# Half of the key-stacking transfers begun by ScalarE's queue instead of SyncE's

**Profiler page.** The page is one execution under the profiler, slowest core; times in us unless marked ns, Lnnn a source line. Parts: engine busy times, 40 slices in busy tenths (PEclk is TensorE's granted clock), DMA queues, the critical chain, the costliest instruction groups (busy, mean ns, idle before and its releaser), DMA issues. The chain is left out here.

```text
span 3212.2 us, 43650 instructions
## 1 busy us (share of the span) xinstructions
PE 2817.8 (88%) x16116; PEld 1270.7 (40%) x16146; DVE 1893.9 (59%) x2255; ACT 1324.3 (41%) x1770; POOL 667.2 (21%) x323
## 2 busy tenths in 40 slices
PE   7799999999974566799999989989989989999989
PEld 4344444444431212344344434434334334334334
DVE  4668777776864245366466467466456556556542
ACT  3233332333322136346336436436526525625621
POOL 0300000000000035134124214305304404403400
PEclk9899999999986656899999999999999999999989
DMA  4544434444454310322432242252252252142222
GB/s 171 164 152 157 157 121 160 157 130 147 146 162 148 88 49 1 101 90 73 121 110 73 98 133 68 90 139 73 86 145 73 73 152 79 60 138 80 69 83 91
DMA packets 181424, 353.92 MB, mean 110 GB/s; under 512 B 46576, under 2 KB 104048, under 8 KB 174960
## 3 DMA queue, kind: packets, MB, share of 16 engines
q1 hardware_dynamic: 181232, 351.41, 35.2%
HBM read 280.05 MB, written 54.53 MB: 104 GB/s over the span
## 5 line engine op out<-in xcount | busy, mean ns | idle before, releaser
L1386 PE MATMUL ps_f<-f_hi,wring 128*128 128x512 f16 x2048 | 661.3, 384 | 38.9 <-DVE f_lo L1796 24.1
L1287 POOL TENSOR_TENSOR split_p<-prob,split_p 128x1024 f16<-128x1024 f32 x256 | 546.4, 2135 | 705.0 <-ACT split_p L1538 705.0
L1725 DVE TENSOR_REDUCE q_max<-ps_s 128x1 f32<-128x512 f32 x512 | 346.7, 681 | 194.9 <-PE ps_s L1394 193.3
L1529 ACT ACTIVATE prob<-ps_t 128x512 f32<-128x512 f32 x512 | 300.2, 593 | 291.0 <-PE ps_t L1411 286.6
L432 PE MATMUL ps_u<-h_hi,up_hi 128*128 128x512 f16 x1024 | 392.4, 383 | 10.5 <-DVE h_lo L646 10.5
L1386 PE MATMUL ps_f<-f_lo,wring 128*128 128x512 f16 x1024 | 392.6, 383 | 0.0
L433 PE MATMUL ps_u<-h_lo,up_hi 128*128 128x512 f16 x1024 | 392.3, 383 | 0.0
L434 PE MATMUL ps_u<-h_hi,up_lo 128*128 128x512 f16 x1024 | 391.6, 382 | 0.0
L1386 PE MATMUL ps_f<-g_hi,wring 128*128 128x512 f16 x1024 | 325.4, 379 | 0.0
L1386 PEld LDWEIGHTS ps_f<-f_hi,wring 128*128 128x128 f16 x2048 | 201.5, 98 | 306.0 <-issue 41.7
L585 ACT ACTIVATE gelu<-ps_u 128x512 f32<-128x512 f32 x128 | 76.3, 596 | 562.9 <-PE ps_u L434 562.9
(11 more groups left out here) (207 smaller groups left out, 4384.3 us busy)
## 6 DMA issues: line engine op xcount, KB each, us to landing
ring<-in_hyper SPq DMA_DIRECT2D x128, 512.0 KB, 4.2
wring<-split_gh SPq DMA_DIRECT2D x128, 512.0 KB, 3.3
wring<-split_attn SPq DMA_DIRECT2D x64, 512.0 KB, 4.2
wring<-split_out SPq DMA_DIRECT2D x64, 512.0 KB, 3.9
qs<-split_p SPq DMA_DIRECT2D x96, 128.0 KB, 4.4
ks<-split_p SPq DMA_DIRECT2D x96, 128.0 KB, 2.8
x_next<-in_x SPq DMA_DIRECT2D x8, 1024.0 KB, 6.8
ring<-in_up SPq DMA_DIRECT2D x16, 512.0 KB, 4.2
```

The costliest lines, as they stand in the source:

```text
L1287: nc.gpsimd.tensor_tensor(p_lo[:, kbi % 2, two, :], prob[:, two, :], p_hi[:, kbi % 2, two, :], ALU.subtract).then_inc(p_lo_done, 1)
L1386: mm = nc.tensor.matmul(ps_f[:, bank, :], lo if term == 2 else hi, r_lo if term == 1 else r_hi, start=(q == 0), stop=(q == count - 1))
L1529: nc.scalar.activation(prob[:, r, :], ps, ACT.Exp, scale=SCORE_SCALE)\
L1725: nc.vector.tensor_reduce(q_max[:, gp % 2, qb, r:r + 1], ps, AX.X, ALU.max)\
```

**Old kernel.**

| | before |
|---|---|
| median of 3 runs | 3214.72 us |
| profiled execution | 3214.26 us, span 3212.2 us |
| mean granted TensorE clock | 0.942 |
| TensorE busy | 2817.8 us (88%) |
| VectorE busy | 1893.9 us (59%) |
| ScalarE busy | 1324.3 us (41%) |
| DMA queue of SyncE | 351.41 MB, 35.2% of 16 engines |
| key-stacking transfers | 96, 128 KB each, 2.8 us from issue to landing (median) |

**Task.**

```python
x = _L0_cond_ref(...)   # gated feed-forward, quantised down projection
x = _L1_cond_ref(...)   # adapter with weights made from the condition
x = _L2_cond_ref(...)   # layer norm with a conditioned bias
# _L3_cond_ref:
q = split(x @ W_q.T)
k = split(x @ W_k.T)
v = split(x @ W_v.T)
attn = softmax(scale * einsum('bnqd,bnkd->bnqk', q, k), axis=-1)
o = einsum('bnqk,bnkd->bnqd', attn, v)
x = x + a_alpha * (o @ W_o.T)
return x + f_alpha * _swiglu(_ada_rmsnorm(x, ...), gate_w, hidden_w, out_w, out_b)
```

**Change tried.** SyncE now begins the key transfers of the first two of the four row groups (j = 0, 1), for each of the three parts; ScalarE begins those of j = 2, 3, after its last instruction of the boundary, having waited for the same banks. The queries stay with SyncE. Sizes, sources and targets of all 24 transfers are as they were, and TensorE waits for the same count.

```diff
                     dst = (qs, ks)[part]
                     for r, src in enumerate((0, 1, 0) if part == 0 else (0, 0, 1)):
-                        for j in range(HG):
+                        for j in range(HG if part == 0 else HG // 2):
                             sp.dma_start(dst[DH * r:DH * r + DH, j:NH:HG, :],
                                          halves[DH * j:DH * j + DH, 2 * part + src, :, :]).then_inc(stack_in, 16)
...
+                def stack_keys(b):
+
+                    wait_all_emptied(act, b, [("k", gg) for gg in range(4)])
+                    for r, src in enumerate((0, 0, 1)):
+                        for j in range(HG // 2, HG):
+                            act.dma_start(ks[DH * r:DH * r + DH, j:NH:HG, :],
+                                          halves[DH * j:DH * j + DH, 2 + src, :, :]).then_inc(stack_in, 16)
+
...
                 for name in "vqk":
                     for gg in range(4):
                         project_high(None, name, gg)
+                stack_keys(None)
...
                         if not last:
                             project_high(b, "k", c)
                         f_high(b, c)
+                    if not last:
+                        stack_keys(b)
```

**Effect.** New time over old: 1.0067, so slower.

The changed kernel takes 3236.03 us (median of 4 runs, 3234.3 to 3237.13) beside 3214.07 us for the kernel before (4 runs, 3210.95 to 3217.46): a ratio of 1.0067, 95% interval 1.0051 to 1.0083, so 22 us slower. Its profiled execution took 3237.13 us, span 3235.1 us.

The account below looks back on a forecast made before the run. TensorE's wait for the keys (28.2 us in all) was taken as bounded by full DMA engines, not issuing. Earlier xa and raw loads would add net 1 us at each of seven boundaries, 7 us: 3222 us, range 3192 to 3238 us.

Parts of the forecast that it names:

- Two queues move the keys no faster: Key transfers at each boundary: DMA engines look full (0.95 at 200 GB/s), so a second queue gains at most 1 us.
- the way to 3194 us: Key transfers: two queues beat 200 GB/s, the wait halves, 18 us over eight boundaries plus clock; faster had chance 0.36.
- SyncE's next loads come earlier and take the keys' bandwidth: After SyncE's key issues: xa and raw start about 4 us earlier, net 1 us more at each of seven boundaries, 7 us.
- The tanh would come 2 us later and still ahead of need: ScalarE after its six issues: tanh comes about 2 us later, at 2620.7, still ahead of TensorE's need.

**Why the prediction held in direction, and which steps missed.**

The forecast was slower, 3222 us in a range of 3192 to 3238 us; the kernel takes 3236.03 us. The loss was 22 us where 7 were forecast. That the time lies in the range, 2 us below its upper end, is in part luck: slower had a chance of 0.38 beside 0.36 for faster, and about half of the loss came by a way that the prediction had put at nothing.

- **Two queues move the keys no faster.** This held. The prediction took it from a DMA share of 0.95 at 200 GB/s. At the last boundary, where no load stands behind the keys, TensorE's first score comes 9.63 us after the first key transfer with six and six transfers on two queues, and 9.64 us with twelve on one. So the way to 3194 us, by which two queues would move the 1.5 MB clearly faster, was not there. (Its sum took 2.2 us for each boundary; the rows give 2.4 us, 2621.42 less 2619.0.)
- **SyncE's next loads come earlier and take the keys' bandwidth.** This held, and it was forecast at 1 us for each of seven boundaries. The loads of xa (1 MB) and raw (0.5 MB), and the weight loads behind them, now begin 5.2 us after the first key transfer instead of 8.4 us (at the boundary of 2633 us, and of 2613 us before), while the keys are still moving; that is 3.2 us earlier, where about 4 were forecast. The wait for the keys grew from 28.2 to 38.8 us, 10.6 us instead of 7, and unevenly: 4.0 us at the first boundary (7.07 us against 3.08), 0.2 to 1.7 us at the next five in time to the first score, nothing at the last, where nothing is loaded for a next batch. With these loads held back until the keys were in, the first score of the first boundary came 9.7 us after its first key transfer (14.1 us in the changed kernel, 10.1 us before).
- **The tanh would come 2 us later and still ahead of need.** This is the step that failed. It counted only ScalarE's six issues, and left out that ScalarE's boundary is followed by the backward branch of its loop. In the kernel before the branch comes just as the keys begin to fill the DMA engines (share 0.12 in the microsecond before it, 0.90 in the one after), and the table load for tanh follows 2.3 us after the last instruction. Now it comes behind the six issues, and the table load follows 5.6 to 6.7 us after the last of them. At the boundary looked at, tanh started 13.5 us after the first key transfer instead of 5.1 us, 2.3 us after TensorE had its keys. TensorE waited for what VectorE makes of it, 16.2 us in all instead of 6.7. It went on at half clock behind that, as it also did behind its wait in the kernel before; its busy time rose by only 1.4 us, so the loss stands in the waits.
- **The main cause.** It is both at once: ScalarE gets to its next tanh too late, because its loop's branch now stands behind transfers in engines that they fill, and SyncE's loads get to the DMA engines too early. With ScalarE's loop written out alone the kernel took 3227.9 us, with the loads held back alone 3232.4 us, with both 3214.4 us beside 3213.6 us for the kernel before (ratio 1.0001, 0.9992 to 1.0011), and the transfers were still split. Writing the loop out in the kernel before brought nothing (3212.96 us beside 3213.64 us). So the loss is these two, each in good part hidden behind the other when only one is mended. Holding the loads back in the kernel before was not run, and with both edits TensorE's wait for the keys was still 33.6 us beside 28.2 us; a few us that cancel in the time aren't excluded.
- **How the branch costs so much.** In windows of 23 us around the boundaries, the instruction queue of the DMA engines (q14) moved 4 packets at the five boundaries where ScalarE looped, only 2 when its loop was written out, and none at the first and last boundary, where no engine jumps back; at the boundary looked at, two of them moved between 2642 and 2644, and the table load started at 2645.45. The packets carry no engine's name; that two of them are ScalarE's is read from this difference. ScalarE's next instructions come over the same DMA engines, then, as the keys, xa and raw. The Trainium skill, Runtime: NRT & Kernel Launch, section "Instruction fetch mechanics", says that a taken branch out of the pages at hand "forces a DMA fetch of the target page before execution can continue"; the trace agrees. In these runs the stall was 2.3 us with the keys just begun, 2.9 to 3.3 us in the middle of twelve key transfers of SyncE's queue, and 5.1 to 6.7 us behind ScalarE's own six.
- **What stays open.** With the branch moved behind TensorE's matmuls and no transfer of ScalarE's, the stall grew by a microsecond at most, not by four. With the keys moved by four wide transfers of SyncE's instead of twelve it was 3.4 to 3.7 us, the branch being where it was before: traffic of another queue alone can add up to 1.4 us. SyncE's early loads add little, as the stall was still 5.1 to 6.4 us with them held back. Whether the rest is queueing behind the traffic of two queues or behind ScalarE's own transfers can't be told from these runs. The fetch did not wait for all of ScalarE's own transfers at every boundary: at the one of 1865.67 us, two instruction packets moved between 1874.5 and 1875.5, while packets of ScalarE's own queue (q10) still moved between 1876.0 and 1876.5 (6 of them); no other instruction packet came between ScalarE's last issue and its table load at 1876.93.

**What to carry to other kernels.**

Before a second engine is given half of the transfers, look at the DMA share while they move: here, at 0.95, there was no room, and the issue time saved was only handed to whatever stood next in the first engine's queue, loads that delayed the transfers TensorE waited for. And look at what the second engine does next: transfers put at the end of its loop's body stand ahead of a backward branch, behind which its instructions have to come over the same full engines (2.3 us grew to 5.1 to 6.7 us here), and that costs time once TensorE waits for what this engine makes next. An edit that mends one of two waits that run side by side shows little (3.6 and 8.1 us here, 21.6 together), so try both together before either is judged.

**What the runs showed of the hardware beyond that.**

- Copies inside the on-chip memory of 32 partitions each, in pieces of 1 KB, moved 200 GB/s at a DMA share of 0.95; the same bytes by a third as many transfers of 96 partitions, from and to the same partitions, moved 272 to 279 GB/s at 0.98 to 1.07. The size of the pieces alone doesn't set the rate.
- A transfer of 128 KB took SyncE 0.60 us to issue (median of 96) with one queue at work; with both at work 0.61 us on SyncE and 0.73 us on ScalarE (medians of 48 each), at most 1.4 and 1.6 us.
- A delay alone can cost more than its wait: with ScalarE's branch late and no transfer moved, TensorE's waits for keys and u grew by 2.6 us in all, and its busy time by 10.6 us; at the boundary looked at, the granted clock still stood at 0.50 from 14 to 16 us after the first key transfer, with TensorE busy throughout, where it was 0.97 in the kernel before.
